# Two mixture-of-experts stages of a one-core kernel: expert results loaded through two DMA queues, all sums on VectorE, output stored through two queues

## The chip, the core and the metric

The kernel runs on one core of a Trainium2 chip. The metric is the device time in microseconds (us) of one execution, and smaller is better. Five engines take part, each with its own instruction stream: TensorE (PE in the profile: matrix products and transposes), VectorE (DVE), ScalarE (ACT), GpSimd (POOL) and SyncE (SP). They meet only at semaphores. DMA transfers are issued by SP, ACT or POOL ("SPq", "ACTq", "POOLq" in a profile) and then run on sixteen DMA engines.

## The reference

Activations `x` have the shape (4, 512, 128) in float32: four batches of 512 tokens. Four layers follow one another, each with a layer norm in front of it and a residual sum behind it.

```python
x = x + causal_attention_16_heads(layernorm(x))      # layer 0
x = x + moe(layernorm(x))                            # layer 1
x = x + linear_attention(layernorm(x))               # layer 2
x = x + moe(layernorm(x))                            # layer 3

def moe(x):                                          # tokens n, experts e = 0..7
    top_vals, top_idx = top_k(x @ Wr, 2)
    combine = one_hot(top_idx) weighted with softmax(top_vals)
    h = silu(x @ Wg[e]) * (x @ Wu[e])
    return sum_e combine[e] * (h @ Wd[e]) / sqrt(12)
```

Each token thus gets the results of two experts, and what has to be added to `x` is the sum of the two.

## The kernel before, in words

**Residual and tiles.** `X` stays in SBUF for the whole kernel: 128 partitions, 16 token tiles of 128, of which four (`BT`) make a batch `g`; `B` is 4. A batch of X is 128x512 float32, 256 KB.

**Expert stages.** They run twice, with `f` = 0 (layer 1) and `f` = 1 (layer 3). Routing sorts token-expert pairs into 39 slot tiles. For each slot tile POOL gathers rows from `xn_dram`, PE computes gate, up and down products, DVE weights the result into `ytile`, and POOL scatters it to its rows of `y_dram` (L582). The first half of `y_dram` holds the result of every token's first choice, the second half that of the second choice. The scatters count up the semaphores `scat0` and `scat1`.

**Reading the results back.** `ffn_sync` on SP waits for the last scatters and then issues eight loads (L607) of 256 KB each, for each batch first the one into `Y0` (first choice), then the one into `Y1` (second choice). Both count on one semaphore per batch, `y_loaded{g}`. `Y0` and `Y1` are parts of the scratch tile `SCR`, and the rows of the profile call them SCR.

**Summing.** For batch 0 DVE adds `Y1` to `Y0` (L615) and then `Y0` to `X` (L619). For batches 1 to 3 POOL adds `Y1` to `Y0` (`pair_sums`, L626), and DVE only adds `Y0` to `X` (L619) once `pair_sum` says so.

**What follows in stage f = 0.** The layer norm of layer 2 goes batch by batch. DVE takes the statistics (`ln_stats`: four of L193, four of L196), ACT takes the root (`ln_scalar_std`, L211), DVE the reciprocal (L202) and the four scalings into `XW` (`ln_scale`, L204). PE transposes the batch (`ln_tensor`, L222), ACT copies it to `XNT` (`ln_scalar_copy`, L215). Then linear attention begins on PE: `project(0)` (L649, L650), `project_values(0)` (L657, which waits for the copies of all four batches), `scores` (L670). The instruction streams are written out by hand and fixed. ACT's goes: root of batch 0, root of 1, copy of 0, root of 2, copy of 1, root of 3, the load of the table of Exp (L479), `exponential(0)` (L715, L717), copies of 2 and 3. PE's goes: transposes of batch 0, `project(0)`, transposes of 1, 2, 3, `project_values(0)`. DVE takes the statistics of batch g before it scales batch g - 1.

**What follows in stage f = 1.** Nothing but the output: SP waits for the sum of each batch (`out_sum`) and issues its store, four of 256 KB (L904); the end waits for all four.

Of the kernel before, what the change touches and what calls it, by code (L numbers as in the profile page):

```python
# [20 lines left out]
B, S, D = 4, 512, 128  # L21
P = 128
T = B * S // P
BT = S // P
# [6 lines left out]
N_SLOT_TILES = (2 * B * S + E * (P - 1)) // P  # L31
# [25 lines left out]
def build(nc, x, wqk, wv, slopes, wq2, wk2, wv2, wo2, wr, wg, wu, wd, consts, pos_in, out):  # L57
    f32, bf16, i32 = mybir.dt.float32, mybir.dt.bfloat16, mybir.dt.int32
    ALU, ACT, AX = mybir.AluOpType, mybir.ActivationFunctionType, mybir.AxisListType
    ds = bass.ds  # L60
    ctx = ExitStack()
    with ctx:
        def sb(name, shape, dt=f32):
            return ctx.enter_context(nc.sbuf_tensor(name, shape, dt))

        def sem(name):
            return ctx.enter_context(nc.semaphore(name))

        def dram(name, shape, dt=f32):
            return nc.dram_tensor(name, shape, dt, kind="Internal").ap()  # L70
# [9 lines left out]
        y_dram = [dram(f"y_dram{f}", ((2 * T + 2) * P, D)) for f in range(2)]  # L80


        X = sb("X", [P, T, D])
# [115 lines left out]
        def ln_scale(dve, link, LN, g):  # L199
            gs = slice(BT * g, BT * g + BT)  # L200
            dve.wait_ge(ln_std, 4 * LN + g + 1)
            link(nc.vector.reciprocal(rstd[:, gs], std[:, gs]))  # L202
            for t in range(BT * g, BT * g + BT):
                last = nc.vector.tensor_scalar(XW[:, t, 0:D], X[:, t, :], mean_var[:, t, 0:1], rstd[:, t:t + 1],  # L204
                                               ALU.subtract, ALU.mult)
            last.then_inc(ln_done, 1)

        def ln_scalar_std(act, LN, g):
            gs = slice(BT * g, BT * g + BT)
            act.wait_ge(ln_var, 4 * LN + g + 1)  # L210
            nc.scalar.activation(std[:, gs], mean_var[:, gs, 1], ACT.Sqrt, bias=eps[:, 0:1]).then_inc(ln_std, 1)  # L211
# [42 lines left out]
        wsel = [sb(f"wsel{i}", [P, E]) for i in range(2)]  # L254
        wslot = [sb(f"wslot{i}", [P, 1]) for i in range(4)]
        ytile = [sb(f"ytile{i}", [P, D]) for i in range(2)]
        Y0 = SCR[:, 0:4096].bitcast(f32).rearrange("p (t d) -> p t d", d=D)
        Y1 = SCR[:, 4096:8192].bitcast(f32).rearrange("p (t d) -> p t d", d=D)

        def ffn_sems(f):  # L260
            names = ("onehots oh_tile oh_place xn_stored gath0 gath1 gath2 gath3 xT xt w gate up silu "
                     "h down wsel y scat0 scat1 y_loaded0 y_loaded1 y_loaded2 y_loaded3 out_sum pair_sum")
            return {**{n: sem(f"f{f}_{n}") for n in names.split()}, **ROUTE_SEMS}


# [2 lines left out]
        FS = [ffn_sems(0), ffn_sems(1)]  # L268
# [196 lines left out]
        def ffn_scalar_route(act, f):  # L465
            s = FS[f]
            act.wait_ge(s["exp_arg"], f + 1)
            nc.scalar.activation(rt[:, 7, :], rt[:, 4, :], ACT.Exp).then_inc(s["pair_exp"], 1)

            C = 2 * T // NCH  # L470
            for c in range(NCH):
                cs = slice(C * c, C * c + C)
                act.wait_ge(s["onehots"], 2 * c + 1)
                nc.scalar.activation(RHS[:, cs, 2, :], RHS[:, cs, 0, :], ACT.Copy,
                                     scale=pcol if c < NCH // 2 else pcol2).then_inc(s["oh_place"], 1)

        def load_table(function):

            nc.scalar.activation(table_out[:, :], table_in[:, :], function)  # L479

        def ffn_scalar(act, f):
            s = FS[f]

            def xt_copy(par, n):
                act.wait_ge(s["xT"], n + 1)
                nc.scalar.activation(xt[par][:, :], PS[:, 0, 0:P], ACT.Copy).then_inc(s["xt"], 1)

            def weights(par, n):

                off = act.value_load(te_off2[0:1, ds(n, 1)], min_val=0, max_val=2 * HID * (E - 1))  # L490
                if not isinstance(n, int) or n >= 2:
                    act.wait_ge(s["up"], n - 1)
                nc.scalar.activation(wcur[par][:, :], WGU[:, ds(off, 2 * HID)], ACT.Copy).then_inc(s["w"], 1)  # L493

            def silu(par, n):
                act.wait_ge(s["gate"], n + 1)
                if not isinstance(n, int) or n >= 2:
                    act.wait_ge(s["down"], n - 1)
                nc.scalar.activation(hs[par][:, :], PS[:, 1 + par, :], ACT.Silu).then_inc(s["silu"], 1)  # L499

            def tiles(r, left=None):
                for q in range(2 if left is None else left):
                    n = r * 2 + q
                    if left is None or q + 2 < left:
                        weights(q % 2, n + 2)
                    if left is None or q + 1 < left:
                        silu((q + 1) % 2, n + 1)
                    if left is None or q + 2 < left:
                        xt_copy(q % 2, n + 2)
            load_table(ACT.Silu)  # L510
            act.wait_ge(s["toff"], f + 1)
            if f == 0:
                act.wait_ge(ld_experts, 16 * 3 * E)
            weights(0, 0)
            xt_copy(0, 0)
            weights(1, 1)
            xt_copy(1, 1)
            silu(0, 0)
            tiles(0)
            with act.Fori(1, N_SLOT_TILES // 4 * 2) as r:  # L520
                tiles(r)
            tiles(N_SLOT_TILES // 4 * 2, left=N_SLOT_TILES % 4)
# [74 lines left out]
        def ffn_sync(sp, f):  # L597
            s = FS[f]
            sp.wait_ge(ln_done, 4 * (1 + 2 * f) + 4)
            sp.wait_ge(s["comb"], f + 1)  # L600
            sp.dma_start(xn_dram[f].rearrange("(p t) d -> p t d", p=P), XW[:, :, :]).then_inc(s["xn_stored"], 16)
            for i in range(2):
                sp.wait_ge(s[f"scat{i}"], 16 * ((N_SLOT_TILES + 1 - i) // 2))
            for g in range(B):
                for choice, Y in enumerate((Y0, Y1)):
                    y = y_dram[f][T * P * choice:T * P * (choice + 1), :].rearrange("(p t) d -> p t d", p=P)
                    sp.dma_start(Y[:, BT * g:BT * g + BT, :], y[:, BT * g:BT * g + BT, :]).then_inc(s[f"y_loaded{g}"], 16)  # L607

        def sum_outputs(dve, f, g):

            s = FS[f]
            gs = slice(BT * g, BT * g + BT)
            if g == 0:
                dve.wait_ge(s["y_loaded0"], 32)
                nc.vector.tensor_tensor(Y0[:, gs, :], Y0[:, gs, :], Y1[:, gs, :], ALU.add).then_inc(s["out_sum"], 1)  # L615
                dve.wait_ge(s["out_sum"], 1)
            else:
                dve.wait_ge(s["pair_sum"], g)
            nc.vector.tensor_tensor(X[:, gs, :], X[:, gs, :], Y0[:, gs, :], ALU.add).then_inc(s["out_sum"], 1)  # L619
            dve.wait_ge(s["out_sum"], g + 2)  # L620

        def pair_sums(pool, f):
            for g in range(1, B):
                pool.wait_ge(FS[f][f"y_loaded{g}"], 32)
                gs = slice(BT * g, BT * g + BT)
                nc.gpsimd.tensor_tensor(Y0[:, gs, :], Y0[:, gs, :], Y1[:, gs, :], ALU.add).then_inc(FS[f]["pair_sum"], 1)  # L626

        out_stored, cchain, rden_ready, ld_pos = (
            sem("out_stored"), sem("cchain"), sem("rden_ready"), sem("ld_pos"))
# [175 lines left out]
        def _(sp):  # L805
# [90 lines left out]
            for j in range(HG):  # L896
                if j < 2:
                    load_max(U - 2 + j, HG - 2 + j)
                load_expert_part(B - 1, j)
            ffn_sync(sp, 0)  # L900
            ffn_sync(sp, 1)
            for g in range(B):
                sp.wait_ge(FS[1]["out_sum"], g + 2)
                sp.dma_start(out[g].rearrange("(t p) d -> p t d", p=P), X[:, BT * g:BT * g + BT, :]).then_inc(out_stored, 16)  # L904
            sp.wait_ge(out_stored, 16 * B)

# [1 line left out]
        def _(pool):  # L908
# [118 lines left out]
            for f in range(2):  # L1027
                route_pool(pool, link, f)
                ffn_pool(pool, f)
                pair_sums(pool, f)  # L1030

        @block.scalar
        def _(act):
# [89 lines left out]
            act.wait_ge(ld_const_rest, 16)  # L1123
            ffn_scalar_route(act, 0)
            ffn_scalar(act, 0)
            ln_scalar_std(act, 2, 0)
            ln_scalar_std(act, 2, 1)
            ln_scalar_copy(act, 2, 0)
# [9 lines left out]
            ln_scalar_copy(act, 3, 3)  # L1138
            ffn_scalar_route(act, 1)
            ffn_scalar(act, 1)  # L1140

        @block.tensor
        def _(pe):
# [156 lines left out]
        def _(dve):  # L1300
# [114 lines left out]
            for g in range(B):  # L1415
                sum_outputs(dve, 0, g)
                ln_stats(dve, link, 2, g)
                if g:
                    ln_scale(dve, link, 2, g - 1)
            ln_scale(dve, link, 2, B - 1)  # L1420
            la_vector(dve, link)
            route_vector(dve, link, 1)
            ffn_vector(dve, 1)
# [38 lines left out]
```

## Time and profile before

| | us |
|---|---|
| median of 3 runs | 572.19 |
| lowest to highest | 570.97 to 573.48 |
| the profiled execution | 571.36 |
| its span in the trace | 569.6 |

| engine | busy us | share of the span |
|---|---|---|
| PE | 459.1 | 81% |
| DVE | 327.4 | 57% |
| ACT | 293.4 | 52% |
| POOL | 285.0 | 50% |

The span is what the trace covers; the profiled execution's own time is 1.8 us longer. Starts in the rows are us from the start of the span. An idle time in brackets is that of the engine just before the instruction, and behind the arrow stands what ended it. The chain of waits is followed back from the last instruction, at each step to what released it. PEclk in the windows is the clock that TensorE was granted, 1.00 being 2.4 GHz and 0.50 being 1.2 GHz.

### The profile page before, as it was taken

To read this page: it belongs to the slowest core of one execution; us is meant where nothing else is said; L and a number is where in the kernel's file an instruction comes from. 1 tells how busy PE (TensorE), PEld (TensorE's weight loads), DVE (VectorE), ACT (ScalarE), POOL (GpSimd) and SP (SyncE) were. 2 spreads that over 40 slices of the span, in tenths; PEclk is the share of its full clock that TensorE was granted. 3 is DMA by queue.
4 is the path that set the end of the run, shared out by engine and by line. 5 is a ranking of instruction groups with operands and counts; after the bars stand their busy time and mean duration, and the time that the engine had idled before them with its cause. 6 is when DMAs were issued, how large, how long until landed. Compare 5 with 4: busy or idle time off the path is not lost.

```text
span 569.6 us, 12220 instructions
## 1 busy us (share of the span) xinstructions
PE 459.1 (81%) x3550; PEld 348.1 (61%) x3551; DVE 327.4 (57%) x1041; ACT 293.4 (52%) x455; POOL 285.0 (50%) x391
## 2 busy tenths in 40 slices
PE   3689999999998725999999934798536999899930
PEld 2433444444443624999999932455536999899920
DVE  5778887888874594444444428247584444444422
ACT  3353666665667424666666611545224666566600
POOL 4652655556555144677777622000054776777622
PEclk9875999999999855999999985799656999999975
DMA  4594533434313011111211222000011111112134
GB/s 116 153 197 129 136 105 99 133 106 121 120 43 110 1 78 24 40 48 48 51 48 48 48 92 76 0 1 0 1 79 26 47 49 48 43 50 50 43 102 139
DMA packets 29253, 40.53 MB, mean 71 GB/s; under 512 B 7161, under 2 KB 20025, under 8 KB 28969
## 3 DMA queue, kind: packets, MB, share of 16 engines
q1 hardware_dynamic: 23856, 29.45, 18.1%
q0 software_dynamic: 5248, 10.75, 7.6%
q8 instruction: 12, 0.20, 0.1%
q14 instruction: 17, 0.13, 0.1%
q10 hardware_dynamic: 120, 0.00, 0.0%
HBM read 27.20 MB, written 11.53 MB: 68 GB/s over the span
## 4 chain that ended last, share of the span: by engine, by line
PE 64%; DVE 14%; DMA 6%; issue 5%; POOL 4%; ACT 4%; ACTq 1%; SPq 0%; POOLq 0%; DVEq 0%
PE PS L431 10%; PE PS L423 10%; PE PS L439 10%; PE PS L1181 7%; PE PS L1217 7%; PE PS L1206 6%; DMA G<-xn_dram,gidx 3%; DVE XW L204 3%; PE PS L670 2%; DVE hs L1355 2%; DMA SCR<-y_dram 2%; POOL y_dram L582 2%; PE PS L414 2%; PE PS L1186 1%; PE PS L222 1%
## 5 line engine op out<-in xcount | busy, mean ns | idle before, releaser
L1099 ACT ACTIVATE SCR<-PS 128x1024 f32<-128x1024 f32 (+1 forms) x96 | 81.1, 881 | 56.6 <-PE PS L1206 54.7
L582 POOL DMA_INDIRECT y_dram<-ytile,sidx x78 | 80.0, 1025 | 54.9 <-PE PS L414 31.2
L531 DVE TENSOR_TENSOR hs<-hs,PS 128x512 f32<-128x512 f32 x78 | 53.6, 688 | 91.0 <-PE PS L431 91.0
L493 ACT ACTIVATE wcur<-WE 128x1024 f32 x78 | 82.6, 1059 | 43.5 <-PE PS L431 33.5
L575 POOL DMA_INDIRECT G<-xn_dram,gidx x78 | 80.3, 1030 | 28.5 <-issue 23.2
L1355 DVE CUSTOM_DVE_ANT_0 hs<-PS,later 128x384 bf16<-128x384 f32 (+1 forms) x128 | 76.5, 622 | 21.4 <-PE PS L1181 21.1
L423 PE MATMUL PS<-xt,wcur 128*128 128x128 f32 x624 | 84.6, 280 | 0.0
L431 PE MATMUL PS<-xt,wcur 128*128 128x128 f32 x624 | 83.8, 278 | 0.0
L439 PE MATMUL PS<-WE,hs 128*128 x624 | 82.6, 275 | 1.3 <-DVE ytile L547 1.3
L423 PEld LDWEIGHTS PS<-xt,wcur 128*128 128x128 f32 x624 | 78.2, 197 | 0.0
L431 PEld LDWEIGHTS PS<-xt,wcur 128*128 128x128 f32 x624 | 77.5, 195 | 0.1
L439 PEld LDWEIGHTS PS<-WE,hs 128*128 128x128 f32 x624 | 75.9, 192 | 1.6 <-issue 1.6
L1181 PE MATMUL PS<-KA,QA 78*128 78x128 bf16 (+3 forms) x256 | 68.4, 321 | 3.3 <-DVE cmax L1360 1.3
L499 ACT ACTIVATE hs<-PS 128x512 f32<-128x512 f32 x78 | 46.6, 597 | 45.7 <-PE PS L423 45.6
L1007 POOL TENSOR_SCALAR_AFFINE_SELECT SCR<-SCR 128x512 f32<-128x512 f32 x64 | 39.8, 634 | 47.3 <-ACT SCR L1099 47.3
L1206 PE MATMUL PS<-QA,KA 113*128 113x512 bf16 (+3 forms) x256 | 51.3, 305 | 0.7 <-ACT SCR L1099 0.7
L1181 PEld LDWEIGHTS PS<-KA,QA 78*128 78x128 bf16 x256 | 21.5, 99 | 49.1 <-DVE cmax L1355 31.6
L1217 PE MATMUL PS<-SCR,VU 128*32 128x128 f32 (+3 forms) x512 | 44.0, 441 | 0.0
L222 PE MATMUL PS<-CON,XW 128*128 128x128 f32 x64 | 13.6, 353 | 35.8 <-DVE XW L204 35.8
L547 DVE TENSOR_SCALAR ytile<-PS,wslot 128x128 f32<-128x128 f32 x78 | 27.4, 351 | 24.2 <-PE PS L439 22.6
L358 POOL TENSOR_TENSOR rt<-rt 128x16 f32<-128x16 f32 x2 | 0.4, 223 | 79.0 <-DVE rt L303 79.0
L222 PEld LDWEIGHTS PS<-CON,XW 128*128 128x128 f32 x64 | 9.4, 180 | 41.1 <-DVE XW L204 31.2
(176 smaller groups left out, 620.8 us busy)
## 6 DMA issues: line engine op xcount, KB each, us to landing
QA<-q_dram SPq DMA_DIRECT2D x16, 288.0 KB
KA<-k_dram SPq DMA_DIRECT2D x48, 96.0 KB
SCR<-y_dram SPq DMA_DIRECT2D x16, 256.0 KB, 5.1
xn_dram<-XW SPq DMA_DIRECT2D x2, 1088.0 KB, 4.1
WE<-wg SPq DMA_DIRECT2D x8, 256.0 KB, 2.8
WE<-wu SPq DMA_DIRECT2D x8, 256.0 KB, 2.8
WE<-wd SPq DMA_DIRECT2D x8, 256.0 KB, 2.9
k_dram<-WE SPq DMA_DIRECT2D x12, 128.0 KB
```

Of the source, the lines that this page charges most:

```text
L423: last = nc.tensor.matmul(PS[:, 1 + par, P * j:P * j + P], wcur[par][:, P * j:P * j + P], xt[par][:, :], start=True, stop=True)
L431: last = nc.tensor.matmul(PS[:, 3 + par, P * j:P * j + P], wcur[par][:, HID + P * j:HID + P * j + P], xt[par][:, :], start=True, stop=True)
L439: last = nc.tensor.matmul(PS[:, 6, 0:D], hs[par][:, P * j:P * j + P], WD[:, ds(off + P * j, P)], start=(j == 0), stop=(j == NJ - 1))
L493: nc.scalar.activation(wcur[par][:, :], WGU[:, ds(off, 2 * HID)], ACT.Copy).then_inc(s["w"], 1)
L531: nc.vector.tensor_tensor(hs[par][:, :], hs[par][:, :], PS[:, 3 + par, :], ALU.mult).then_inc(s["h"], 1)
L575: nc.gpsimd.indirect_dma_start(G[n % 4][:, :], None, xn_dram[f], bass.IndirectOffsetOnAxis(gidx[:, n:n + 1], axis=0), bounds_check=T * P - ...
L582: nc.gpsimd.indirect_dma_start(y_dram[f], bass.IndirectOffsetOnAxis(sidx[:, n:n + 1], axis=0), ytile[n % 2][:, :], None, bounds_check=(2 * ...
L1099: nc.scalar.activation(PT[par][:, a0:a0 + na, SEG[kb]:SEG[kb] + n], src, ACT.Exp).then_inc(exp_done, 1)
L1181: last = nc.tensor.matmul(seg, QA[hg][0:KROWS, S * a + P * i:S * a + P * i + P], KA[hg][0:KROWS, S * a:S * a + n], start=(a == a0), stop=( ...
L1206: last = nc.tensor.matmul(PS[:, bank, c:c + n], KA[hg][0:MROWS, S * a + P * kb:S * a + P * kb + P], QA[hg][0:MROWS, S * a + P * kb:S * a + ...
L1217: last = nc.tensor.matmul(PS[32 * a:32 * a + 32, 6, P * kb:S], VU[par][:, kb, a, :], PT[par][:, a, SEG[kb]:SEG[kb] + S - P * kb], start=(k ...
L1355: nc.vector.tensor_tensor_reduce(out=masked[(NM * hg + k) % 2][:, 0:n], in0=PS[:, (NM * hg + k) % 2, 0:n], in1=later[:, S - n:S], scale=1. ...
```

## The change

Four things are altered around the two places where expert results are read back.

1. The loads go through two queues. SP waits for the scatters and issues the four loads of `Y0`; ACT, after its last instruction of the expert stage, waits for the same scatters and issues the four loads of `Y1`. Each load has a semaphore of its own.
2. POOL's `pair_sums` are gone, and so is DVE's L615. DVE adds `Y0` to `X` and then `Y1` to `X`, two instructions of 128x512 for every batch.
3. The four output stores are shared: SP issues those of batches 0 and 2, ACT those of batches 1 and 3.
4. In stage f = 0 DVE scales batch g right after its statistics; before, the sums and the statistics of the next batch stood between.

```diff
         def ffn_sync(sp, f):
...
+            load_results(sp, f, 0, Y0)
+
+        def load_results(queue, f, choice, Y):
             for i in range(2):
-                sp.wait_ge(s[f"scat{i}"], 16 * ((N_SLOT_TILES + 1 - i) // 2))
+                queue.wait_ge(FS[f][f"scat{i}"], 16 * ((N_SLOT_TILES + 1 - i) // 2))
+            y = y_dram[f][T * P * choice:T * P * (choice + 1), :].rearrange("(p t) d -> p t d", p=P)
             for g in range(B):
-                for choice, Y in enumerate((Y0, Y1)):
-                    y = y_dram[f][T * P * choice:T * P * (choice + 1), :].rearrange("(p t) d -> p t d", p=P)
-                    sp.dma_start(Y[:, BT * g:BT * g + BT, :], y[:, BT * g:BT * g + BT, :]).then_inc(s[f"y_loaded{g}"], 16)
+                queue.dma_start(Y[:, BT * g:BT * g + BT, :], y[:, BT * g:BT * g + BT, :]
+                                ).then_inc(FS[f][f"y_loaded{choice}{g}"], 16)
...
-            if g == 0:
-                dve.wait_ge(s["y_loaded0"], 32)
-                nc.vector.tensor_tensor(Y0[:, gs, :], Y0[:, gs, :], Y1[:, gs, :], ALU.add).then_inc(s["out_sum"], 1)
-                dve.wait_ge(s["out_sum"], 1)
-            else:
-                dve.wait_ge(s["pair_sum"], g)
-            nc.vector.tensor_tensor(X[:, gs, :], X[:, gs, :], Y0[:, gs, :], ALU.add).then_inc(s["out_sum"], 1)
-            dve.wait_ge(s["out_sum"], g + 2)
-
-        def pair_sums(pool, f):
-            for g in range(1, B):
-                pool.wait_ge(FS[f][f"y_loaded{g}"], 32)
-                gs = slice(BT * g, BT * g + BT)
-                nc.gpsimd.tensor_tensor(Y0[:, gs, :], Y0[:, gs, :], Y1[:, gs, :], ALU.add).then_inc(FS[f]["pair_sum"], 1)
+            for choice, Y in enumerate((Y0, Y1)):
+                dve.wait_ge(s[f"y_loaded{choice}{g}"], 16)
+                nc.vector.tensor_tensor(X[:, gs, :], X[:, gs, :], Y[:, gs, :], ALU.add).then_inc(s["out_sum"], 1)
+                dve.wait_ge(s["out_sum"], 2 * g + choice + 1)
...
             for g in range(B):
-                sp.wait_ge(FS[1]["out_sum"], g + 2)
+                if g % 2:
+                    continue
+                sp.wait_ge(FS[1]["out_sum"], 2 * g + 2)
...
             ffn_scalar_route(act, 0)
             ffn_scalar(act, 0)
+            load_results(act, 0, 1, Y1)
...
             ffn_scalar(act, 1)
+            load_results(act, 1, 1, Y1)
+            for g in (1, 3):
+                act.wait_ge(FS[1]["out_sum"], 2 * g + 2)
+                act.dma_start(out[g].rearrange("(t p) d -> p t d", p=P), X[:, BT * g:BT * g + BT, :]).then_inc(out_stored, 16)
...
                 sum_outputs(dve, 0, g)
                 ln_stats(dve, link, 2, g)
-                if g:
-                    ln_scale(dve, link, 2, g - 1)
-            ln_scale(dve, link, 2, B - 1)
+                ln_scale(dve, link, 2, g)
```

On DVE, from the first sum of stage f = 0 on, this stood in a row before:

```order
L615 TENSOR_TENSOR SCR<-SCR 128x512 [waits f0_y_loaded0]
L619 TENSOR_TENSOR X<-X,SCR 128x512 [waits f0_out_sum]
L193 BN_STATS half_stat<-X 128x6 [waits f0_out_sum]
L193 BN_STATS half_stat<-X 128x6 x3
L196 BN_AGGR mean_var<-half_stat 128x2 [waits dve_chain]
L196 BN_AGGR mean_var<-half_stat 128x2 x3
L619 TENSOR_TENSOR X<-X,SCR 128x512 [waits f0_pair_sum]
L193 BN_STATS half_stat<-X 128x6 [waits f0_out_sum]
L193 BN_STATS half_stat<-X 128x6 x3
L196 BN_AGGR mean_var<-half_stat 128x2 [waits dve_chain]
L196 BN_AGGR mean_var<-half_stat 128x2 x3
L202 RECIPROCAL stat<-stat 128x4 [waits ln_std]
```

And this stands there now (L619 is by chance the line of the sum in both):

```order
L619 TENSOR_TENSOR X<-X,SCR 128x512 [waits f0_y_loaded00]
L619 TENSOR_TENSOR X<-X,SCR 128x512 [waits f0_y_loaded10,f0_out_sum]
L193 BN_STATS half_stat<-X 128x6 [waits f0_out_sum]
L193 BN_STATS half_stat<-X 128x6 x3
L196 BN_AGGR mean_var<-half_stat 128x2 [waits dve_chain]
L196 BN_AGGR mean_var<-half_stat 128x2 x3
L202 RECIPROCAL stat<-stat 128x4 [waits ln_std]
L204 TENSOR_SCALAR XW<-X,mean_var,stat 128x128 [waits dve_chain]
L204 TENSOR_SCALAR XW<-X,mean_var,stat 128x128 x3
L619 TENSOR_TENSOR X<-X,SCR 128x512 [waits f0_y_loaded01]
L619 TENSOR_TENSOR X<-X,SCR 128x512 [waits f0_y_loaded11,f0_out_sum]
```

The reciprocal and the scalings of batch 0 now stand ahead of the sums and statistics of batch 1, and the sums of batch 1 are two.

On ACT, between the last silu of stage f = 0 and the first copy to XNT, the order is now:

```order
L500 ACTIVATE hs<-PS 128x512 [waits f0_down,f0_gate]
L610 DMA SCR<-y_dram 128x512 [waits f0_scat1,f0_scat0]
L610 DMA SCR<-y_dram 128x512 x3
L211 ACT_TABLE_LOAD
L211 ACTIVATE stat<-mean_var,eps 128x4 [waits ln_var] x2
L215 ACTIVATE XNT<-PS 128x512 [waits ln_transposed]
```

The table load of the root stood right behind the silu before, and now stands behind the wait for the scatters and the four loads. The two roots still stand ahead of the first copy to XNT, as they did.

## Rows read from the trace of the kernel before

**Rows 1.** The page: chain that ended last, by engine.

```profile
PE 64%; DVE 14%; DMA 6%; issue 5%; POOL 4%; ACT 4%; ACTq 1%; SPq 0%; POOLq 0%; DVEq 0%
```

**Rows 2.** Chain of waits behind stage f = 0: start us, us, what.

```profile
345.94 2.41 DVE XW L204 x4
...
349.55 0.61 ACT XNT L215
...
350.20 2.08 PE PS L649 x2
352.27 1.71 PE PS L650 x2
...
354.87 0.60 ACT XNT L215
...
355.67 1.28 ACT L479
...
360.18 1.97 PE PS L657 x8
```

**Rows 3.** Timeline, stage f = 0: start us, us, engine, line, operation, idle before.

```profile
341.18 0.69 DVE L615 TENSOR_TENSOR SCR<-SCR 128x512 f32<-128x512 f32 x1 [7.04 <-DMA SCR<-y_dram]
341.90 0.69 DVE L619 TENSOR_TENSOR X<-X,SCR 128x512 f32<-128x512 f32 x1
...
342.63 0.87 DVE L193 BATCH_NORM_STATS2 half_stat<-X 128x6 f32<-128x128 f32 x4
343.54 0.38 DVE L196 BATCH_NORM_AGGREGATE mean_var<-half_stat 128x2 f32<-128x6 f32 x4
...
343.95 0.30 ACT L211 ACTIVATE stat<-mean_var,eps 128x4 f32<-128x4 f32 x1 [11.84 <-DVE mean_var L196]
...
345.18 2.57 POOL L626 TENSOR_TENSOR SCR<-SCR 128x512 f32<-128x512 f32 x2 [1.38 <-DMA SCR<-y_dram]
...
355.37 0.29 ACT L211 ACTIVATE stat<-mean_var,eps 128x4 f32<-128x4 f32 x1
...
355.69 0.18 DVE L202 RECIPROCAL stat<-stat 128x4 f32<-128x4 f32 x1 [1.08 <-ACT stat L211]
355.90 1.11 DVE L204 TENSOR_SCALAR XW<-X,mean_var,stat 128x128 f32<-128x128 f32 x4
```

**Rows 4.** Timeline: DMA issues, ACT's four at the kernel's start and SP's eight.

```profile
0.82 3.66 ACTq L1059 DMA_DIRECT2D slope<-slopes  x4
...
337.19 3.65 SPq L607 DMA_DIRECT2D SCR<-y_dram  x8
```

**Rows 5.** L607, stage f = 0, issues at 337.2 and 337.6 alone.

```profile
DMA to landing us min/median/max: 3.2/3.4/3.6
```

**Rows 6.** Windows, f = 0: us, busy by engine (PE, PEld, DVE, ACT, POOL), PEclk, DMA, GB/s.

```profile
338.00:339.00 1.00, 0.00 (x0) 0.00 (x0) 0.00 (x0) 0.00 (x0) 0.00 (x0) 0.50 0.65 119
...
340.00:341.00 1.00, 0.00 (x0) 0.00 (x0) 0.00 (x0) 0.00 (x0) 0.00 (x0) 0.50 0.96 354
```

**Rows 7.** Chain of waits at the end of the span, stage f = 1.

```profile
549.68 0.32 SPq L607
...
551.94 7.04 DMA SCR<-y_dram
...
562.62 0.69 DVE X L619
```

**Rows 8.** L607, stage f = 1, issues at 552.4 and 552.9 alone.

```profile
DMA to landing us min/median/max: 5.5/6.5/7.4
```

**Rows 9.** L904, the last output store alone, issued at 563.3.

```profile
DMA to landing us min/median/max: 2.5/2.5/2.5
```

**Rows 10.** Windows: loads of f = 1, last store, then TensorE behind f = 0.

```profile
554.00:555.00 1.00, 0.00 (x0) 0.00 (x0) 0.82 (x2) 0.00 (x0) 0.00 (x0) 0.50 0.89 164
...
564.00:565.00 1.00, 0.00 (x0) 0.00 (x0) 0.00 (x0) 0.00 (x0) 0.00 (x0) 0.50 1.03 288
...
364.00:365.00 1.00, 1.00 (x2) 0.17 (x2) 0.29 (x1) 0.49 (x1) 0.00 (x0) 0.51 0.00 0
...
364.00:372.00 8.00, 7.16 (x27) 4.01 (x27) 2.39 (x5) 4.10 (x7) 0.00 (x0) 0.94 0.00 0
```

More of the change, by code:

```diff
@@ L261, in ffn_sems @@
             names = ("onehots oh_tile oh_place xn_stored gath0 gath1 gath2 gath3 xT xt w gate up silu "
-                     "h down wsel y scat0 scat1 y_loaded0 y_loaded1 y_loaded2 y_loaded3 out_sum pair_sum")
+                     "h down wsel y scat0 scat1 y_loaded00 y_loaded01 y_loaded02 y_loaded03 "
+                     "y_loaded10 y_loaded11 y_loaded12 y_loaded13 out_sum")
             return {**{n: sem(f"f{f}_{n}") for n in names.split()}, **ROUTE_SEMS}
@@ L1029, in _ @@
                 ffn_pool(pool, f)
-                pair_sums(pool, f)
         @block.scalar
```

## The prediction, made before the changed kernel ran

> **What bounds the kernel now.** I read the chain of waits first, since an edit is worth something only on it. PE carries 64% of it, DMA 6% and POOL 4% [rows 1]; the products of the expert stages are untouched. The change sits in two short stretches in which PE has nothing to do: the one behind expert stage f = 0 (A), and the end of the kernel (B). I read each with the chain (who is last), then the timeline (how long each step is), then the windows (is the DMA full).
>
> Stretch A. SP issues eight loads from 337.19 on in 3.65 us, about 0.46 each [rows 4]. The first two land 3.2 and 3.6 us after their issues, at 340.4 and 341.2 [rows 5], and DVE starts at 341.18 [rows 3]. The chain then runs over the scaling of batch 0 (ends 348.35), its copy at 349.55, project(0) at 350.20, the copy of batch 1 at 354.87, the table load of 1.28, to project_values(0) at 360.18 [rows 2]. Ahead of that table load stands the root of batch 3, at 355.37 [rows 3]. From it to project_values(0) there is only a fixed row of ACT work, 360.18 - 355.37 = 4.81 us. So the question of A is when that root starts.
>
> Stretch B. Loads are issued from 549.68 on, the sixth lands at 551.94 + 7.04 = 558.98, POOL sums, and DVE adds the last batch from 562.62 to 563.31 [rows 7]. The last store is issued then and lands 2.5 us later, at 565.8 [rows 9]. The remaining 3.8 us of the 569.6 are the closing of the program and stay. The question of B is when the last sum ends.
>
> **The change, stretch A.** One batch on DVE now costs: a sum 0.72 (341.18 to 341.90), a second 0.73 (to 342.63), statistics 0.91 (to 343.54), aggregation until ACT's root starts 0.41 (to 343.95), the root until the reciprocal 0.32 (355.37 to 355.69), reciprocal until scaling 0.21, scaling 1.11 [rows 3]. That is 4.41 us, all in one line, because each batch waits for its own root. Before, the root ran beside the sum and statistics of the next batch, and POOL did three of the sums.
>
> - Batch 0 is ready sooner: with DVE starting at 341.18 its scaling ends at 341.18 + 4.41 = 345.6 instead of 348.35. Of the 2.75 us, 1.3 are POOL's doing: the four scalings took 2.41 beside POOL's two sums (345.18 to 347.75) and take 1.11 without [rows 2, 3].
> - Most of that is not passed on. ACT's fixed order has the root of batch 1 ahead of the copy of batch 0. That root needs batch 1's statistics, which DVE now takes behind batch 0's scaling: 345.6 + 0.72 + 0.73 + 0.91 + 0.41 = 348.4. The copy starts at about 348.6 (before 349.55 [rows 2]), project(0) at 349.3 (before 350.20).
> - What is late next is DVE. The root of batch 3 can start at 341.18 + 3 x 4.41 + 2.77 = 357.2. Before, it started at 355.37 behind the copy of batch 1, which had waited for project(0), and not for DVE. PE no longer matters there: project(0) takes 2.08 + 1.71 = 3.8, so that copy is through at about 354.6. A loses 357.2 - 355.4 = 1.8 us if DVE begins at 341.18.
> - DVE begins earlier. Y0 and Y1 of batch 0 are both issued at 337.19; the second was issued at 337.6 before. The earliest landing seen is 340.4, the old time of the pair 341.2; DVE starts on Y0 alone. That is worth 0 to 0.8; I take 0.5, since the two share the first microseconds. Loads of later batches are wanted at 345 and after, and have landed by then.
> - ACT's own part costs nothing. At SP's 0.46 an issue, its four end at 339.1 and the table load behind them at 340.4; at the 0.9 that ACT's issues at the kernel's start took [rows 4], at 342.2. The first root is wanted at 343.4 or later, so 1.2 to 3 us of idle time cover it. From 1.2 us an issue on it would show, one for one.
>
> A: +1.8 - 0.5 = **+1.3 us**, bounds +1.0 and +1.8.
>
> At 340 the sixteen DMA engines were 0.96 busy with 354 GB/s [rows 6]. The Trainium skill, DMA: Bandwidth & Descriptors, section "Issuing engines are not separate DMA queues", says that transfers of different issuing engines run on the same sixteen DMA engines, and that a second issuer saves only sequencer time. By that rule the first pair gains no more than the 0.4 us between its two issues, against the 0.5 that I take.
>
> **The change, stretch B.** Two things leave the path: four of SP's eight issues (4 x 0.46 = 1.8 us ahead of the last load), and POOL.
>
> - Landings. The last two loads were issued at 552.4 and 552.9 and landed by 552.9 + 7.4 = 560.3 [rows 8]. Now they are issued at about 551.2. The transfer is the limit, not the issue: eight times 0.26 MB is 2.1 MB, at 354 GB/s [rows 6] 5.9 us, and in A the data began in the second from 338, some 1.3 us behind the first issue. That gives 549.68 + 1.3 + 5.9 = 556.9 at the earliest. But the stream had slow seconds (0.89 busy with only 164 GB/s at 554 [rows 10]), and the stores of batches 0 and 1 now enter it. I take 559.0, between 556.9 and 560.3.
> - Sums. DVE has eight of 0.72, 5.8 us from about 553, which is to 558.8: just beside the loads. Behind the last landing stand one or two, 0.7 to 1.4. The last sum ends at 559.0 + 1.1 = 560.1 (before 563.31).
> - Stores. The last one took 2.5 us with the DMA to itself, one second of it 1.03 busy [rows 9, 10]. The store of batch 2 now goes some 1.5 us ahead of it, so the two may overlap: 0 to 0.7 more, I take 0.2. Two queues save nothing here, as each store is issued when its sum is there.
>
> B: the last store lands at 560.1 + 2.5 + 0.2 = 562.8 instead of 565.8, **-3.0 us**. Bounds: last landing at 557.5 and 0.7 of sum give 558.2 + 2.5 = 560.7, -5.1; last landing at the old 560.3, 1.4 of sums and 0.7 of overlap give 564.9, -0.9.
>
> **Sum.** +1.3 - 3.0 = -1.7 us; against the profiled execution that is 571.36 - 1.7 = 569.7. That execution is 0.8 us below the median of 572.19; on the median's scale the changed kernel comes to 570.5. The bounds add up to -4.1 and +0.9.
>
> **Rivals.**
>
> 1. The end gains its full amount: loads without slow seconds, DVE keeping up. For it: only the DMA and one sum are left there. Against: the slow second at 554 came before a store was in the way, so it may come again. A at +1.0 and B at -5.0 give -4.0: 568.2, faster.
> 2. Two queues give nothing, and only the freed POOL counts. The first pair lands at 341.2, A is +1.8. The last landing stays at 560.3, then one sum and the store: 561.0 + 2.5 + 0.2 = 563.7, -2.1. Net -0.3: 571.9. For it: DMA engines full at 340 [rows 6]; against: they were 0.65 busy at 338. The page cited above points to this rival.
> 3. Slower, through TensorE's clock. The granted clock was still 0.51 in the second from 364, more than 4 us after PE began unbroken work at 360.18, and then rose: 0.94 over 364 to 372 [rows 2, 10]. PE's pauses in A grow. If the rise came a batch of linear attention later, the 7.16 us of PE work of those eight would take up to twice as long, nearly all on the chain. With +5 of it, A's +1.3 and B's -3.0 the net is +3.3: 575.5. It is slower by more than can be told from 4.6 us of this on. Against: the unbroken run starts with the same instructions out of the same low clock, 1.3 us later.
>
> That ACT comes late to its loads, and the change doesn't do what it says, is unlikely: nothing stands on ACT between the last silu and them, so it has no chance of its own.
>
> **How the numbers follow.** The forecast, from -2.86 to about +0.9: 0.42. Rival 1 and what lies between it and the forecast: 0.32. Rival 2: 0.20. Rival 3: 0.06. A measurement of this kernel can tell about 0.5%, 2.86 us, from no change. Faster by more: 0.32. Within it: 0.42 + 0.20 = 0.62. Slower: 0.06. The range goes from just below rival 1, 567.6, to the upper bound of the sum, 572.19 + 0.9 = 573.0. Rival 3 and the far end of rival 1 stay outside.
>
> **What the changed profile would show.** In A: the four scalings of batch 0 take 1.1 us and end near 345.1; the root of batch 1, not the transposes, is what the first copy to XNT stands behind; the root of batch 3 starts at 356.7 and project_values(0) at 361.5 (before 360.2, A is wrong); DVE leads the chain from 341 to 357. In B, counted from the first issue of a load: last landing at 9.3 (before 10.6), end of the last sum at 10.4 (before 13.6), last store landed at 13.1 (before 16.1). The prediction is wrong if DVE waits for loads at batches 1 to 3 of f = 0, if sums take longer than 0.72, or if the last store lands over 15 us behind that first issue.

## The result

The changed kernel takes 566.26 us (median of 5 runs, 565.20 to 567.29) where the kernel before takes 572.56 us on the same chip (570.97 to 574.19). The ratio is 0.9896, with a 95% interval from 0.9871 to 0.9921: 6.3 us or 1.0% faster. I had forecast 1.7 us faster, and the time lies below my range of 567.6 to 573.0 us.

The spans of the two profiled executions are 569.6 and 563.4 us. I cut both at the same three events: the first issue of a load in stage f = 0, project_values(0) on PE (stretch A ends), and the first issue of a load in f = 1 (stretch B begins and runs to the end of the span).

| us | before | after | difference | forecast |
|---|---|---|---|---|
| start to first issue, f = 0 | 337.19 | 337.09 | -0.10 | 0 |
| stretch A | 22.99 | 24.68 | +1.69 | +1.3 |
| between A and B | 189.50 | 189.00 | -0.50 | 0 |
| stretch B | 19.92 | 12.63 | -7.29 | -3.0 |
| span | 569.6 | 563.4 | -6.2 | -1.7 |

So nearly all that I missed lies in B.

### Stretch A after

Timeline of the changed kernel behind stage f = 0 (start us, us, engine, line, operation, idle before and its releaser), answering to [rows 3, 4]:

```profile
337.09 1.75 SPq L610 DMA_DIRECT2D SCR<-y_dram  x4
337.09 1.82 ACTq L610 DMA_DIRECT2D SCR<-y_dram  x4
338.95 1.28 ACT L211 ACT_TABLE_LOAD   x1 [8.24 <-issue]
341.15 1.42 DVE L619 TENSOR_TENSOR X<-X,SCR 128x512 f32<-128x512 f32 x2 [7.12 <-DMA SCR<-y_dram]
...
344.47 1.11 DVE L204 TENSOR_SCALAR XW<-X,mean_var,stat 128x128 f32<-128x128 f32 x4
...
348.26 0.30 ACT L211 ACTIVATE stat<-mean_var,eps 128x4 f32<-128x4 f32 x1 [4.04 <-DVE mean_var L196]
348.46 0.58 ACT L215 ACTIVATE XNT<-PS 128x512 f32<-128x512 f32 x1
...
349.10 2.07 PE L643 MATMUL PS<-XNT,WQ 128*128 128x512 f32 x2 [2.35 <-ACT XNT L215]
...
352.60 0.30 ACT L211 ACTIVATE stat<-mean_var,eps 128x4 f32<-128x4 f32 x1 [3.56 <-DVE mean_var L196]
...
356.94 0.30 ACT L211 ACTIVATE stat<-mean_var,eps 128x4 f32<-128x4 f32 x1 [2.99 <-DVE mean_var L196]
...
361.77 1.97 PE L651 MATMUL PS<-WV,XNT 128*128 128x64 f32 x8 [2.00 <-ACT XNT L215]
```

What to see: both queues issue together, and the table load stands in idle time. The four scalings of batch 0 take 1.11 us (2.41 in [rows 2]) and end at 345.6, as forecast, 2.8 us sooner than before. Of this lead 1.1 us are left at project(0), which starts at 349.10 (before 350.20), since the first copy to XNT stands right behind the root of batch 1 at 348.26. None is left at the root of batch 3. The roots of batches 1, 2 and 3 follow at 4.34 us each (348.26, 352.60, 356.94), all released by DVE: that is the row of 4.4 us a batch in which nothing runs beside the root. From the root of batch 3 to project_values(0) it is 4.83 us, and before it was 4.81.

DVE starts 4.06 us behind the first issue, where before it was 3.99. The two queues gave nothing for this start.

The prediction says that PE has nothing to do in this stretch. That is too much: in the kernel before PE was busy for 10.12 of the 15 us from 349 on.

### Stretch B after

Timeline of the changed kernel at the end, answering to [rows 7]:

```profile
550.77 1.75 SPq L610 DMA_DIRECT2D SCR<-y_dram  x4
550.78 1.80 ACTq L610 DMA_DIRECT2D SCR<-y_dram  x4
554.82 5.77 DVE L619 TENSOR_TENSOR X<-X,SCR 128x512 f32<-128x512 f32 x8 [7.10 <-DMA SCR<-y_dram]
556.27 3.29 SPq L900 DMA_DIRECT2D out<-X  x2
557.73 3.29 ACTq L1140 DMA_DIRECT2D out<-X  x2
```

The last two issues of each queue by their line, answering to [rows 8]:

```profile
L610 SPq DMA_DIRECT2D SCR<-y_dram x2: 426/429/432, 551.6 to 552.1; - x2
...
DMA to landing us min/median/max: 6.0/6.7/7.0
```

DVE does its eight sums without a pause, from 554.82 to 560.6, that is until 9.8 us behind the first issue (before 13.6). The last load lands at 552.1 + 7.0 = 559.1, 8.35 us behind the first issue (before 10.6), in time for the sum that needs it. The last store is there at 563.0. That is 12.2 us behind the first issue (before 16.1), a gain of 3.9 us, 0.9 more than forecast.

The other 3.4 us are not in any transfer or sum. In the waits of SP's queue, the kernel before has these two behind the last store (who waits, for whom, us in total, times, longest):

```profile
SPq L62 <- PEq L62: 3.6, 1, 3.6
SPq L62 <- DMA out<-X: 2.1, 1, 2.1
```

and the changed kernel:

```profile
SPq L62 <- DMA out<-X: 3.4, 1, 3.4
...
SPq L62 <- PEq L62: 0.2, 1, 0.2
```

L62 is the closing of the program, where all engines meet. The releaser that the trace names, PE, had long been there: in the kernel before its closing DRAIN was at 545.6. The instructions of that line show who was last. Before:

```profile
L62 POOLq DRAIN  x1: 9087/9087/9087, 560.3 to 560.3; - x1
...
L62 SPq COMPARE_BRANCH  x1: 38/38/38, 565.8 to 565.8; - x1
...
L62 SPq EVENT_SEMAPHORE  x1: 17/17/17, 569.6 to 569.6; - x1
```

After:

```profile
L62 POOLq DRAIN  x1: 8553/8553/8553, 548.3 to 548.3; - x1
...
L62 SPq COMPARE_BRANCH  x1: 38/38/38, 563.0 to 563.0; - x1
...
L62 SPq EVENT_SEMAPHORE  x1: 17/17/17, 563.3 to 563.3; - x1
```

POOL closes with a DRAIN. Before, it began at 560.3, still under POOL's last sums (559.05 + 2.99 = 562.04), and ended at 569.4, 7.35 us behind the last of them. SP had its store at 565.8 and then waited 3.6 us for POOL. After, POOL's last work is the last scatter (548.50 + 0.98 = 549.48), the drain ends at 556.9, 7.4 us behind it, and nobody waits for it. So what bounded the end before was not the last store but POOL: its last sum plus 7.35 us. I call this theory D; the experiments test it.

### The profile page after: what moved, and what is told of

Read it like the earlier page. It is cut to its first block, busy times and chain, and to the rows that moved or that the text cites. A ratio compares the mean times of both kernels' runs of the same rounds, so it can differ in the third digit from the quotient of the medians.

```text
span 563.4 us, 12230 instructions
## 1 busy us (share of the span) xinstructions
PE 459.4 (82%) x3550; PEld 348.4 (62%) x3551; DVE 329.5 (58%) x1047; ACT 293.4 (52%) x455; POOL 277.3 (49%) x385
## 4 chain that ended last, share of the span: by engine, by line
PE 65%; DVE 16%; issue 5%; DMA 5%; POOL 4%; ACT 3%; ACTq 1%; SPq 0%; POOLq 0%; DVEq 0%
PE PS L424 11%; PE PS L432 11%; PE PS L440 11%; PE PS L1181 7%; PE PS L1217 6%; PE PS L1206 6%; DVE XW L204 3%; DVE hs L1355 2%; DMA G<-xn_dram,gidx 2%; PE PS L664 2%; DVE X L619 2%; PE PS L415 2%; DMA SCR<-y_dram 1%; DVE half_stat L193 1%; POOL y_dram L583 1%
## 5 line engine op out<-in xcount | busy, mean ns | idle before, releaser
L222 PE MATMUL PS<-CON,XW 128*128 128x128 f32 x64 | 13.6, 349 | 35.4 <-DVE XW L204 35.4
L548 DVE TENSOR_SCALAR ytile<-PS,wslot 128x128 f32<-128x128 f32 x78 | 27.4, 351 | 24.2 <-PE PS L440 22.6
```

## The experiments

The kernels were measured in four groups, each on one chip beside the kernel before, which had a median of 572.56, 571.85, 573.23 and 572.35 us there. The group stands in the second column; medians compare best within one group. A and B are the stretches above, read from each profiled execution; "last sum" is counted from the first issue in f = 1.

| kernel | group | median us | ratio to before, 95% interval | A | last sum | B |
|---|---|---|---|---|---|---|
| changed | 1 | 566.26 | 0.9896 (0.9871 to 0.9921) | 24.7 | 9.8 | 12.6 |
| POOL memset behind the last sum | 2 | 570.41 | 0.9981 (0.9968 to 0.9993) | 24.7 | 9.8 | 17.5 |
| POOL memset behind batch 1's sum | 2 | 568.27 | 0.9945 (0.9924 to 0.9967) | 24.5 | 9.7 | 14.5 |
| before, f = 1 sums on DVE | 2 | 567.07 | 0.9910 (0.9888 to 0.9932) | 24.1 | 11.7 | 14.4 |
| before, new order alone | 3 | 572.01 | 0.9986 (0.9959 to 1.0013) | 23.7 | 13.2 | 19.5 |
| changed, one queue for loads | 3 | 567.10 | 0.9896 (0.9835 to 0.9956) | 24.0 | 11.9 | 14.7 |
| changed, stores on SP | 3 | 565.77 | 0.9862 (0.9801 to 0.9923) | 24.8 | 9.9 | 12.7 |
| changed, old order | 2 | 563.52 | 0.9852 (0.9833 to 0.9871) | 22.6 | 10.0 | 12.8 |
| old order, one queue, stores on SP | 3 | 564.97 | 0.9855 (0.9796 to 0.9914) | 22.9 | 11.7 | 14.5 |
| the same, stores held | 4 | 568.54 | 0.9931 (0.9906 to 0.9955) | 21.6 | 11.7 | 17.3 |
| changed, again | 4 | 565.75 | 0.9870 (0.9846 to 0.9893) | 24.8 | 10.0 | 12.7 |
| changed, old order, again | 4 | 563.00 | 0.9837 (0.9817 to 0.9857) | 21.8 | 9.9 | 12.7 |

### POOL's closing drain

To the changed kernel one small instruction is added on POOL, which does no work for anybody; the second kernel has 4 in place of 8.

```diff
                 route_pool(pool, link, f)
                 ffn_pool(pool, f)
+            pool.wait_ge(FS[1]["out_sum"], 8)
+            nc.gpsimd.memset(carrier[:, :], 0.0)
```

> The changed kernel with one more instruction on POOL at the very end: a 16x1 memset that waits for the last sum of stage f = 1. Theory D (POOL's closing drain of about 7.35 us behind its last instruction set the end of the kernel before, and the change took it off the path): the memset ends about 0.15 us behind the last sum, the drain 7.35 later, so the span ends at 560.75 + 7.35 + 0.25 = 568.3 instead of 563.4, +4.9 us. Rival S (the gain at the end came from the sums and loads being faster, and the drain is incidental): a memset of 0.1 us that nobody waits for changes nothing, 0 +- 0.5 us.

> The same memset on POOL, but waiting for the sum of batch 1 only, 2.9 us earlier. Theory D: drain ends at 557.85 + 7.35 = 565.2, span 565.5, +2.1 us. Rival S: 0. If the drain's length depended on what runs beside it rather than on POOL's last instruction, the two kernels would not differ by 2.9 us.

The line of the closing with the memset behind the last sum, and its memset in the timeline:

```profile
L62 POOLq DRAIN  x1: 7453/7453/7453, 560.8 to 560.8; - x1
...
L62 SPq COMPARE_BRANCH  x1: 38/38/38, 563.2 to 563.2; - x1
...
L62 SPq EVENT_SEMAPHORE  x1: 17/17/17, 568.5 to 568.5; - x1
```

```profile
560.86 0.09 POOL L1027 MEMSET carrier<- 16x1 f32 x1 [11.15 <-DVE X L619]
```

and with the memset behind batch 1's sum:

```profile
L62 POOLq DRAIN  x1: 7455/7455/7455, 556.7 to 556.7; - x1
...
L62 SPq COMPARE_BRANCH  x1: 38/38/38, 561.9 to 561.9; - x1
...
L62 SPq EVENT_SEMAPHORE  x1: 17/17/17, 564.3 to 564.3; - x1
```

A memset of 0.09 us adds 4.9 us to stretch B (17.5 against 12.6); the earlier one adds 1.9 us. The medians are 4.15 and 2.0 us above that of the changed kernel, which was measured in another group. The two memset kernels were measured side by side: they differ by 2.14 us in the median (2.9 expected), with ranges that do not meet, and by 3.0 us in B. In both the stores are done well before the end, by 5.3 and 2.4 us. The drain is 7.45 us long both times. Theory D holds in sign and size, and a memset that comes 3.0 us earlier costs 3.0 us less of B; rival S, with no change, is out.

Next, the other way round: the kernel before with nothing but the sums of f = 1 moved to DVE.

```diff
+            if f == 1:
+                dve.wait_ge(s[f"y_loaded{g}"], 32)
+                nc.vector.tensor_tensor(X[:, gs, :], X[:, gs, :], Y0[:, gs, :], ALU.add).then_inc(s["pair_sum"], 1)
+                dve.wait_ge(s["pair_sum"], g + 1)
+                nc.vector.tensor_tensor(X[:, gs, :], X[:, gs, :], Y1[:, gs, :], ALU.add).then_inc(s["out_sum"], 1)
+                dve.wait_ge(s["out_sum"], g + 1)
+                return
...
-                pair_sums(pool, f)
+                if f == 0:
+                    pair_sums(pool, f)
```

> The kernel before with one part of the change alone: in stage f = 1 DVE adds Y0 and Y1 to X itself for all four batches, POOL does nothing there. One queue for the loads, stores on SP, stretch A untouched. Theory D: stretch B from the first issue to the end of the span falls from 19.9 us to 12.7 to 14.2, total -5.7 to -7.2 us against before. Theory of the prediction (no drain, only POOL's sums gone): the end moves by the last sum alone, -0.3 to -2.5 us.

B falls from 19.9 to 14.4 us, 5.5 of the change's 7.3, which is 0.2 us less than the smallest fall expected. The median falls by 4.8 us, less than the 5.7 to 7.2 expected; what the other executions lacked is not shown. In the profiled one, the slowest of its four with 568.23 us, A was 1.1 us longer although nothing was altered there:

```profile
343.12 0.69 DVE L622 TENSOR_TENSOR SCR<-SCR 128x512 f32<-128x512 f32 x1 [7.52 <-DMA SCR<-y_dram]
...
347.12 0.69 DVE L626 TENSOR_TENSOR X<-X,SCR 128x512 f32<-128x512 f32 x1 [1.26 <-POOL SCR L633]
```

Its first pair landed 4.5 us behind the first issue (3.99 before), and POOL got batch 1 later, so that DVE waited 1.26 us. When eight loads in one queue land differs from execution to execution by this much. The prediction's theory of -0.3 to -2.5 us is out.

### The queues

Loads on SP alone, in the old order of issue; then, apart from that, stores on SP alone.

```diff
-            load_results(act, 0, 1, Y1)
...
-            load_results(act, 1, 1, Y1)
...
             for g in range(B):
+              for choice, Y in enumerate((Y0, Y1)):
```

> The changed kernel with all eight loads of both stages on SP's queue again, in the old order (Y0 and Y1 of batch 0, then of batch 1 and so on), each with its own semaphore; stores still on two queues. Theory Q (the two queues bring nothing for the first pair): first pair complete at 3.7 to 4.0 us behind the first issue against 4.0 to 4.05 with two, stretch A 24.6 us as in the changed kernel. End: the last load lands 8.7 to 10.6 us behind the first issue, against 8.3, stretch B 12.6 to 14.2, total 0 to +1.5 us. Rival (two queues are what made the end faster): stretch B over 14.5, total +2 us or more.

```diff
             for g in range(B):
-                if g % 2:
-                    continue
                 sp.wait_ge(FS[1]["out_sum"], 2 * g + 2)
...
-            for g in (1, 3):
-                act.wait_ge(FS[1]["out_sum"], 2 * g + 2)
```

> The changed kernel with all four output stores on SP. The stores come 1.45 us apart and an issue takes 0.39, so no store waits for another's issue: total 0 us, stretch B 12.6. Rival (a queue works its stores off one after the other): the last store lands later by up to 1 us.

The sums at the end with one queue for the loads:

```profile
550.01 4.04 SPq L611 DMA_DIRECT2D SCR<-y_dram  x8
...
553.05 1.47 DVE L620 TENSOR_TENSOR X<-X,SCR 128x512 f32<-128x512 f32 x2 [6.09 <-DMA SCR<-y_dram]
554.76 0.69 DVE L620 TENSOR_TENSOR X<-X,SCR 128x512 f32<-128x512 f32 x1 [0.23 <-DMA SCR<-y_dram]
...
558.12 0.69 DVE L620 TENSOR_TENSOR X<-X,SCR 128x512 f32<-128x512 f32 x1 [2.67 <-DMA SCR<-y_dram]
559.02 2.87 DVE L620 TENSOR_TENSOR X<-X,SCR 128x512 f32<-128x512 f32 x4 [0.21 <-DMA SCR<-y_dram]
```

With one queue Y0 lands sooner, and DVE starts 3.0 us behind the first issue instead of 4.05. But it then waits 2.67 us for the Y1 of batch 1, and the last sum ends at 11.9 instead of 9.8. In stage f = 0 it is the early start that counts: DVE starts 3.2 us behind the first issue instead of 4.06, and A is 24.0 instead of 24.7. So for the loads two queues lose 0.6 us in A, where I had expected next to nothing, and gain 2.1 us in B, where I had expected 0 to 1.6. B is over the 14.5 that I had set as the rival's sign, so that the second queue is a part of what made the end faster. The changed kernel was not measured beside this one, but the next kernel was, which differs from it only in the store queue: 565.77 us against 567.10 with one queue for the loads, 1.3 us less, with ranges that overlap slightly. The store queues do nothing that can be told: 12.7 against 12.6 us.

### The order of the layer norm

The old order in the changed kernel, and the new order in the kernel before.

```diff
                 ln_stats(dve, link, 2, g)
-                ln_scale(dve, link, 2, g)
+                if g:
+                    ln_scale(dve, link, 2, g - 1)
+            ln_scale(dve, link, 2, B - 1)
```

> The changed kernel with the old order of the layer norm in stage f = 0 (the scaling of batch g behind the sums and statistics of batch g+1), everything else as changed. Theory O (scaling first makes every batch wait for its own root on DVE and costs stretch A): from the first issue of a load to project_values(0) 22.4 us instead of 24.7, total -2.3 us against the changed kernel. Rival (batch 0 scaled first helps, because PE starts sooner, and two sums a batch cost the 1.7): A stays at 24.7 or gets longer, 0 to +1 us.

```diff
                 ln_stats(dve, link, 2, g)
-                if g:
-                    ln_scale(dve, link, 2, g - 1)
-            ln_scale(dve, link, 2, B - 1)
+                ln_scale(dve, link, 2, g)
```

> The kernel before with the new order alone: batch g scaled right behind its statistics in stage f = 0, POOL still sums batches 1 to 3. One batch on DVE is then 3.68 us plus what POOL's sums slow it: stretch A 22.9 to 23.9 us against 23.0 before, total 0 to +0.9 us. Rival (the new order is a gain by itself): stretch A under 22.5, total -0.5 us or more.

With the old order A is 22.6 us (22.4 expected), 2.1 less than in the changed kernel; the median, 563.52 us, is the best so far. Its timeline:

```profile
344.41 1.39 DVE L619 TENSOR_TENSOR X<-X,SCR 128x512 f32<-128x512 f32 x2
344.52 0.30 ACT L211 ACTIVATE stat<-mean_var,eps 128x4 f32<-128x4 f32 x1 [3.78 <-DVE mean_var L196]
...
347.21 1.12 DVE L204 TENSOR_SCALAR XW<-X,mean_var,stat 128x128 f32<-128x128 f32 x4
...
354.85 0.60 ACT L215 ACTIVATE XNT<-PS 128x512 f32<-128x512 f32 x1 [3.54 <-PE PS L222]
...
355.35 0.29 ACT L211 ACTIVATE stat<-mean_var,eps 128x4 f32<-128x4 f32 x1
```

The root of batch 0 (344.52) runs beside DVE's next sums, and DVE never waits for it. The scaling takes 1.12 us in the old order too, with POOL silent: the 2.41 before was POOL's doing, not the order's. The more of the four scalings stands beside POOL's sums, the longer they take: 1.30 us with about 0.45 us of them beside POOL (new order alone, batch 1), 1.78 with about 0.9 (f = 1 sums on DVE), 2.41 with 1.8 (before). The root of batch 3 is again held by the copy of batch 1, as in [rows 2, 3], no longer by DVE. So theory O holds in the changed kernel.

In the kernel before, the new order alone makes A 0.7 us longer (expected -0.1 to +0.9) and does nothing to the median that can be told. But this does not show what the order costs there, for in the profiled execution the pair of batch 1 landed late, and DVE waited for POOL:

```profile
344.98 4.39 POOL L626 TENSOR_TENSOR SCR<-SCR 128x512 f32<-128x512 f32 x3 [9.33 <-DMA SCR<-y_dram]
...
346.34 0.69 DVE L619 TENSOR_TENSOR X<-X,SCR 128x512 f32<-128x512 f32 x1 [1.16 <-POOL SCR L626]
```

POOL began batch 1 8.0 us behind the first issue, where in the kernel before it began 5.35 us behind it. DVE's wait of 1.16 us is more than the 0.7 by which A grew. With one sum a batch on DVE the new order may thus cost nothing; that stays open.

### What is left without queues and order, and the slow loads

Old order, loads and stores on SP: of the change only DVE's sums remain.

> The changed kernel with the old order, one queue for the loads and all stores on SP: of the change only DVE's sums and the silent POOL are left. If these carry the whole gain: stretch A 22.4 us, stretch B 12.6 to 14.2, total -2.3 to -0.7 us against the changed kernel. If the two queues matter beside them, it is slower than the changed kernel with the old order alone by over 1 us.

The median is 564.97 us. B is 14.5 us, against 19.9 before and 12.8 with the old order and two load queues: the larger part of the gain, 5.4 us of B, comes from moving the sums from POOL to DVE, and the second load queue adds 1.7 there. B lies above the 12.6 to 14.2 expected, and the kernel is 1.45 us slower than the one with two load queues, as expected if the queues matter; these two medians are from different groups. In its own group stands the kernel with one load queue and the new order (and shared stores), at 567.10 us: 2.1 us more, with ranges that do not meet, which again speaks for theory O. In the last of its kind every store waits for the last sum:

```diff
-                sp.wait_ge(FS[1]["out_sum"], 2 * g + 2)
+                sp.wait_ge(FS[1]["out_sum"], 2 * B)
```

> The kernel with the old order, one queue for loads and all stores on SP, in which no store is issued before all eight sums are done. Theory L (eight loads behind one another in one queue land late by themselves, since in stage f = 0 without any store they also took 6.5 to 7.4 us from issue to landing): last sum ends 11.7 us behind the first issue as with early stores, and the end comes 1 to 2 us later for the held stores. Rival W (the store of batch 0 slows the loads): last sum ends at 9.8 us as with two queues.

The last sum ends 11.7 us behind the first issue, as with early stores: the stores do not slow the loads, and rival W is out. Held stores cost B 2.8 us (17.3 against 14.5), more than the 1 to 2 expected: all four then have to land behind the last sum, which takes 5.1 us. Why the middle loads of one queue land late stays open. In stage f = 1 it came in all six kernels with eight loads in one queue, and in the seven with two queues of four DVE never waited more than 0.4 us behind its first pair. In stage f = 0 it does not always come: the last two kernels are the same up to there, and DVE waited 1.16 us for the Y1 of batch 1 in the first (A 22.9) and not at all in the second (A 21.6).

### Side by side

> The changed kernel as it is, once more, on the same chip as the next: about 566.3 us, first issue to project_values(0) 24.7 us, first issue to the end of the span in stage f = 1 12.65 us.

> The changed kernel with the old order in stage f = 0, once more, beside the changed one. Theory O: 22.6 us in stretch A, 12.7 in B, total 2.1 us less than the changed kernel. Rival (its lead over the changed kernel in separate comparisons came from the chip): no difference.

On one chip, beside each other, the changed kernel takes 565.75 us (564.46 to 566.87) and the one with the old order 563.00 us (562.76 to 564.29): 2.75 us less, and the ranges do not meet. That kernel is the fastest of this study, 0.9837 of the kernel before. Here A was 21.8 us, 0.7 less than in its first execution. 0.26 of it is DVE's earlier start (3.89 us behind the first issue against 4.15). For the rest TensorE's granted clock differs, after PE had in both been at the transposes of batch 0 and at project(0): 0.84 in the two us from 352 on in this one,

```profile
352.00:354.00 2.00, 1.53 (x6) 0.59 (x4) 1.90 (x7) 0.43 (x1) 0.00 (x0) 0.84 0.01 4
```

and 0.50 in the other:

```profile
352.00:354.00 2.00, 2.00 (x5) 0.81 (x4) 1.93 (x6) 0.00 (x0) 0.00 (x0) 0.50 0.01 4
```

With the clock up sooner, project(0) and the transposes behind it end sooner, and the copy that holds the root of batch 3 starts 16.2 instead of 17.3 us behind the first issue, so that DVE is what is left to wait for. Why the clock rose sooner is not shown.

## Why the prediction was wrong

**The failed step is the sentence "The remaining 3.8 us of the 569.6 are the closing of the program and stay."** I counted the time between the last store's landing and the end of the span as fixed, and asked only when the last sum ends. In it SP waited 3.6 us for POOL's drain. The true question of B was which is last, the last store or POOL's last instruction plus about 7.35 us. By the rows of before it was POOL: 562.04 + 7.35 = 569.4, against 565.8. The row that says so is among the waits of SP's queue in the trace of before, and I passed it by. With the last POOL work at 549.5 the closing shrinks to 0.4 us: -3.4 us. That one term takes the forecast from -1.7 to -5.1 us, inside the interval of the measurement (4.5 to 7.4 us faster).

**Landings, sums and stores at the end:** forecast -3.0, measured -3.9, inside the bounds of -5.1 and -0.9. The last load landed at 8.35 us (forecast 9.3), DVE's eight sums ran as one row, and the store of batch 2 cost the last one nothing. The slow stretch that I allowed for did not come with two queues. (What the prediction calls a second is a window of 1 us.) The lower bound was itself wrong: it has the last sum end at 558.2, while the prediction's own row of eight sums on DVE lasts until 558.8, so that it should have been -4.5.

**Stretch A:** forecast +1.3, measured +1.69, inside the bounds of +1.0 and +1.8. The mechanism was right but for DVE's start: scaling in 1.11 us, the first copy behind the root of batch 1, roots every 4.34 us (4.41 summed), DVE as the new bound. The mis-sized term is DVE's earlier start, taken at 0.5 and measured at -0.07: the first pair now lands at 4.0 and 4.3 us, where one queue has Y0 there at 3.2 or before. I had allowed 0.3 of the 0.8 us for the two sharing the first microseconds; it took all of it. None of the signs that I named for a wrong prediction came: DVE waited for no load at batches 1 to 3, the sums took 0.72 us, and the last store landed at 12.2 us. None of them looked behind the last store.

**Between the stretches** 0.5 us came free. About 0.4 of it lies inside expert stage f = 1, which was not altered: its first gate product came 1.49 us later than before (433.87 against 432.38), its last scatter only 1.09 (548.50 against 547.41). Over all profiled executions of this study the part between A and B lies between 188.5 and 190.2 us, so the 0.5 need not be the change's.

**The rivals.** Rival 1 (the end gains its full amount) was nearest, with -4.0 us, but not for its reason: the landings and sums gave 3.9 of the 5.0 that it takes for B, and the drain, which it does not have, gave 3.4. Rival 2, that two queues give nothing, is right for the first pair in A, where they even lose 0.6 us against one queue with a semaphore for each load, and wrong for B, where they give 2.1 us. The Trainium skill, DMA: Bandwidth & Descriptors, section "Issuing engines are not separate DMA queues", would allow only the spared issue time. In stage f = 1 the last load was issued 3.2 us behind the first with one queue and 1.3 with two, which is 1.9 us: close to the 2.1 measured at the last sum, less than the 2.5 at the last landing (10.9 against 8.35), and the wait of 2.67 us in the middle of the one-queue run is not issue time. Rival 3, the clock, did not occur: from project_values(0) to project(1) it took 6.10 us (before 6.19), and what follows kept its pace.

## What to carry to other kernels

When the end of a kernel is at stake, do not book the time behind the last store as overhead: look up which engine reaches the closing last, and what its own closing costs. An engine's last small instruction can be worth far more than its duration: here one of 0.09 us on POOL was worth 4.9 us, so a job shared out to POOL near the end has to be priced with POOL's drain. And scaling a batch as soon as possible did not help where it left DVE with nothing to do beside the wait for the root.

## What the runs showed of the hardware

- POOL's closing drain ended 7.3 to 7.4 us behind POOL's last instruction in all thirteen profiled executions: behind a sum (9.09 us from its start at 560.3), behind a scatter (8.55 us long) and behind a memset of 0.09 us (7.45 us long, twice). SP's drain took 0.013 us, DVE's 0.017. All these kernels use indirect transfers on POOL, so whether it is as long without them was not tried.
- Two load queues trade the first landing for the last: the first load is there after 3.7 to 4.2 us, with one queue after 2.8 to 3.2; in stage f = 1 the last load is there after 8.3 to 8.6 us, with one queue after 10.1 to 10.9.
- The four scalings of 128x128 on DVE took 2.41 us where POOL summed beside most of them, and 1.11 us where it did not, in either order.
- The clock of TensorE rose at different moments in two executions of one program, and that was worth about 0.5 us of stretch A.
